# A two-layer graph network kernel: the rows that no edge reaches go to the output by copies and accumulating DMAs

**Profiler page.** One profiled execution on the slowest core, in us unless ns is written; L12 is line 12 of the kernel. 1 busy time (PEld: TensorE's weight loads), 2 busy tenths in 40 slices (PEclk: granted clock), 3 DMA queues, 4 the chain that ended last, 5 costly groups with the idle time before them and its releaser, 6 DMA issues. The chain is left out here.

```text
span 751.5 us, 9436 instructions
## 1 busy us (share of the span) xinstructions
PE 504.5 (67%) x2180; PEld 284.0 (38%) x2180; DVE 477.3 (64%) x1170; ACT 285.2 (38%) x449; POOL 384.6 (51%) x466
## 2 busy tenths in 40 slices
PE   5788344654565713446614457999999999999972
PEld 2745233443443511223302233444444444444431
DVE  8667555535566664557755455777777787788750
ACT  1725222222222552548941222435444443444300
POOL 2434646664455563554348776445555554555210
PEclk9989566677577765557866679999999999999996
DMA  6566687786977656896642332212121112111000
GB/s 186 192 198 200 199 226 259 169 156 98 256 185 210 144 103 261 235 307 216 217 151 77 108 114 77 60 44 58 44 74 44 57 55 61 44 57 58 22 24 9
DMA packets 47415, 98.76 MB, mean 131 GB/s; under 512 B 20463, under 2 KB 21379, under 8 KB 46606
## 3 DMA queue, kind: packets, MB, share of 16 engines
q1 hardware_dynamic: 31394, 62.05, 28.9%
q0 software_dynamic: 16000, 36.47, 16.8%
HBM read 62.50 MB, written 41.54 MB: 138 GB/s over the span
## 5 line engine op out<-in xcount | busy, mean ns | idle before, releaser
L873 PE MATMUL bank<-WT,hT 128*128 128x512 f16 x480 | 114.1, 389 | 0.0
L932 PE MATMUL bank<-WA,base 128*128 128x512 f32 x160 | 75.6, 616 | 15.2 <-DVE base L1299 14.5
L854 PE MATMUL bank<-Pt,mask 128*128 128x512 f32 x40 | 33.6, 935 | 53.1 <-DVE Pt L1156 22.1
L873 PEld LDWEIGHTS bank<-WT,hT 128*128 128x128 f16 x480 | 46.6, 100 | 50.9 <-issue 4.9
L478 POOL DMA_INDIRECT xg<-x_dram,idx_all x40 | 45.6, 1140 | 35.3 <-POOL idx_all L493 31.6
L330 DVE TENSOR_TENSOR base<-base,bo_rot 128x1024 f32<-128x1024 f32 (+1 forms) x28 | 33.2, 1187 | 46.8 <-DMA base<-x_dram 46.8
L873 PE MATMUL bank<-WT,M 128*128 128x512 f16 x240 | 56.0, 384 | 0.0
L827 PE MATMUL bank<-ident,hd 128*128 128x128 f32 x20 | 7.9, 396 | 71.0 <-DVE hd L1057 71.0
L572 POOL TENSOR_TENSOR WT<-WT,bo_sb 128x512 f32<-128x512 f32 x20 | 25.2, 1262 | 58.9 <-issue 44.7
L932 PEld LDWEIGHTS bank<-WA,base 128*128 128x128 f32 x160 | 29.5, 195 | 50.6 <-issue 30.1
L1043 DVE BATCH_NORM_STATS2 st<-xg 128x6 f32<-128x512 f32 x20 | 13.8, 692 | 49.6 <-DMA xg<-x_dram,idx_all 49.6
(11 more groups left out here) (251 smaller groups left out, 1453.3 us busy)
## 6 DMA issues: line engine op xcount, KB each, us to landing
base<-x_dram SPq DMA_DIRECT2D x39, 512.0 KB, 4.9
out_dram<-base SPq DMA_DIRECT2D x39, 512.0 KB, 6.0
Pt<-psort_scratch SPq DMA_DIRECT2D x20, 256.0 KB, 3.7
x1c_scratch<-XO SPq DMA_DIRECT2D x20, 256.0 KB, 2.4
XO<-drec_scratch SPq DMA_DIRECT2D x1, 2542.0 KB, 13.7
XO<-skey_scratch SPq DMA_DIRECT2D x1, 1271.0 KB, 14.8
WA<-wq_dram SPq DMA_DIRECT2D x1, 1024.0 KB, 9.6
WA<-wk_dram SPq DMA_DIRECT2D x1, 1024.0 KB, 6.9
```

Of the source, the lines that this page charges most:

```text
L854: eng.matmul(banks[q][:, :], mask[q][:, :], Pt[q][:, :], start=True, stop=True).then_inc(bp_cum, 1)
L873: last = eng.matmul(bank[:, :], h_parts[:, a, k * C:(k + 1) * C], w_parts[:, w, c, k, :], start=(k == 0 and i == 0), stop=(k == 3 and i == 2))
L932: last = eng.matmul(banks[7][:, :], oT[b][:, k * C:(k + 1) * C], wo_sb[:, k, :], start=(k == 0), stop=(k == 3))
```

**Timings so far.**

- median of 3 runs: 748.91 us
- span of the profiled execution: 751.5 us
- PE / DVE / ACT / POOL busy: 504.5 / 477.3 / 285.2 / 384.6 us
- DMA packets: 98.76 MB
- HBM read / written: 62.50 / 41.54 MB
- DVE L330 (chunk addition), 28 times: 33.2 us busy, 1187 ns each, 46.8 us idle before it
- POOL L330, 12 times: 28.1 us busy, 2348 ns each
- chunk load, from issue to landing: 4.9 us median
- chunk store, from issue to landing: 6.0 us median
- DMA share in slices of 40 us from 80 us: 0.80, 0.73, 0.78, 0.77, 0.58, 0.81, 0.79, 0.49

**Reference program.**

```python
# x: 10000 x 512, 2500 edges (src, dst)
h = relu(layernorm(x))
x = x + L0(h, src, dst, edge_attr_20, edge_weight, edge_attr_3)   # messages, segment sum by src
h = relu(layernorm(x))
x = x + L1(h, (src, dst), Wq, bq, Wkv, bkv, Wo, bo)   # attention over edges, by dst
# L1 ends with: o @ Wo.T + bo
return x
```

**Change tried.** The chunks in SBUF, their loads, additions and stores are gone. SyncE issues 20 memory-to-memory copies (512 rows of x to the same rows of `out`, the last one 272) one after the other at the start. In steps 1 to 9 of stage A GpSimd issues 20 DMAs, two or three to a step, whose source is `bo_sb`, repeated over rows, and which accumulate into `out`; each waits for the copies of its group of four. In stage C the scatters to `out` wait for all of them. Stage A of GpSimd runs its first 10 steps unrolled as before, stage B the same number.

```diff
+ROWS_A_COPY = 4 * P
+def copied_rows(c):
+    return min(ROWS_A_COPY, N - c * ROWS_A_COPY)
...
@@ SyncE, ahead of stage A
-            base_load(0, 0)
-            base_load(1, 1)
-            base_store(0, 0, g_base, 1)
-            with eng.Fori(0, (FIRST - 2) // 2) as k:
-                for b in range(2):
-                    base_load(2 * k + 2 + b, b)
-                    base_store(2 * k + 1 + b, 1 - b, g_base, 2 * k + 2 + b)
+            for c in range(NT):
+                rows = bass.ds(c * ROWS_A_COPY, copied_rows(c))
+                eng.dma_start(out[rows, :].rearrange("(p k) d -> p (k d)", p=16),
+                              x[rows, :].rearrange("(p k) d -> p (k d)", p=16)).then_inc(d_copy[c // 4], 16)
@@ SyncE, stage A
-                if real(tau):
-                    base_load(FIRST + tau, b)
-                if isinstance(tau, int) and tau == 0:
-                    base_store(FIRST - 1, 1, g_base, FIRST)
-                elif real(tau - 1):
-                    base_store(FIRST + tau - 1, 1 - b, v_base, tau)
@@ SyncE, stage B
-                if isinstance(tau, int) and 0 <= tau - 2 < REST:
-                    base_load(FIRST + NT + tau - 2, b)
-                if isinstance(tau, int) and 0 <= tau - 3 < REST:
-                    base_store(FIRST + NT + tau - 3, 1 - b, v_base, NT + tau - 2)
@@ GpSimd, ahead of stage A
-            with eng.Fori(0, FIRST // 2) as k:
-                for b in range(2):
-                    add_bias(eng, 2 * k + b, b, g_base)
@@ GpSimd, stage A, behind the gather of the step
+                if isinstance(tau, int) and 1 <= tau < PEEL_A + 4:
+                    for c in spread(tau - 1, PEEL_A + 3):
+                        eng.wait_ge(d_copy[c // 4], 64)
+                        n = copied_rows(c)
+                        p = P if n == ROWS_A_COPY else 16
+                        rows = out[bass.ds(c * ROWS_A_COPY, n), :].rearrange("(p k) d -> p k d", p=p)
+                        eng.dma_start(rows, bo_sb[0:p, :].unsqueeze(1).broadcast_to([p, n // p, D]),
+                                      accum_op=ALU.add).then_inc(d_add, 16)
@@ GpSimd, stage C, ahead of the first scatters to out
+                    eng.wait_ge(d_add, 16 * NT)
@@ VectorE, stage A
-                if real(tau):
-                    add_bias(eng, FIRST + tau, b, v_base)
@@ VectorE, stage B
-                if isinstance(tau, int) and 0 <= tau - 2 < REST:
-                    add_bias(eng, FIRST + NT + tau - 2, b, v_base)
```

More of the change, by code:

```diff
@@ L73, in sent_with @@
     return NT * (step - 1) // (PEEL - 1), NT * step // (PEEL - 1)
-def chunk_width(c):
-    return FLAT - c * CH if isinstance(c, int) and c == NCH - 1 else CH
+def copied_rows(c):
+    return min(ROWS_A_COPY, N - c * ROWS_A_COPY)
 def over_tiles(eng, lag, step, peel=PEEL):
@@ L112, in gnn_kernel @@
     SCALE = 1.0 / math.sqrt(DH)
-    x_flat = x.rearrange("n d -> (n d)").rearrange("(p f) -> p f", p=P)
-    out_flat = out.rearrange("n d -> (n d)").rearrange("(p f) -> p f", p=P)
     ctx = ExitStack()
@@ L155, in gnn_kernel @@
         bq_sb, bk_sb, bv_sb, bo_sb = (sb(n, [P, D]) for n in ("bq_sb", "bk_sb", "bv_sb", "bo_sb"))
-        bo_rot = sb("bo_rot", [P, D])
         key_row = sb("key_row", [P, EP])
@@ L201, in gnn_kernel @@
         xg = pair("xg", [P, D])
-        base = pair("base", [P, CH + 2 * H])
+        base = pair("base", [P, 2 * D + 2 * H])
         qk, hs_o = sb("qk", [P, 2, D]), sb("hs_o", [P, 4, D])
@@ L291, in gnn_kernel @@
             sem(n) for n in ("p_pre", "v_hid", "s_soft", "p_filt", "s_filt"))
-        base_in, base_out, v_base, g_base = sems("base_in"), sems("base_out"), sem("v_base"), sem("g_base")
+        d_copy, d_add = [sem(f"d_copy{c}") for c in range(5)], sem("d_add")
         a_x = sems("a_x")
@@ L320, in gnn_kernel @@
                 "vs carry vw cum den o oTp oTs yp yv yg").split())
[L322 to L331, removed]
         def high_rows(eng, s):
@@ L362, in _ @@
             eng.dma_start(w1s_sb[:, :, :], w1s).then_inc(d_wl0, 16)
-            eng.dma_start(bo_rot[:, :], bass.AP(bo2.tensor, 0, [[0, P // 8], [D // 8, 8], [1, D]]))\
-               .then_inc(d_bias, 16)
             eng.wait_ge(g_const, 8)
@@ L380, in sorted_columns @@
                            .then_inc(s, 16)
[L382 to L390, removed]
-            base_load(0, 0)
-            base_load(1, 1)
-            base_store(0, 0, g_base, 1)
-            with eng.Fori(0, (FIRST - 2) // 2) as k:
-                for b in range(2):
-                    base_load(2 * k + 2 + b, b)
-                    base_store(2 * k + 1 + b, 1 - b, g_base, 2 * k + 2 + b)
-            def step_a(tau, b):
-                if real(tau):
-                    base_load(FIRST + tau, b)
-                if isinstance(tau, int) and tau == 0:
-                    base_store(FIRST - 1, 1, g_base, FIRST)
-                elif real(tau - 1):
-                    base_store(FIRST + tau - 1, 1 - b, v_base, tau)
+            for c in range(NT):
+                rows = bass.ds(c * ROWS_A_COPY, copied_rows(c))
+                eng.dma_start(out[rows, :].rearrange("(p k) d -> p (k d)", p=16),
+                              x[rows, :].rearrange("(p k) d -> p (k d)", p=16)).then_inc(d_copy[c // 4], 16)
+            def step_a(tau, b):
                 if isinstance(tau, int) and tau in (2, 4, 6):
@@ L420, in step_a @@
                     eng.dma_start(src_keys, bass.AP(skey.tensor, 0, [[0, P], [1, KW + 1]])).then_inc(d_sk, 16)
-            over_tiles(eng, 2, step_a, PEEL_A + 6)
+            for tau in range(PEEL_A + 6):
+                step_a(tau, tau % 2)
             for b in range(2):
@@ L450, in step_b @@
                     eng.dma_start(x1c[bass.ds(P * t, P), :], XO[:, t, :]).then_inc(b_x1c[b], 16)
-            over_tiles(eng, 4, step_b, REST + 4)
+            over_tiles(eng, 4, step_b, 6)
             for b in range(2):
-                eng.wait_ge(base_out[b], 8 * NCH)
                 eng.wait_ge(b_x1c[b], 8 * NT)
@@ L502, in _ @@
             eng.wait_ge(d_init, 64)
-            eng.wait_ge(d_bias, 80)
-            with eng.Fori(0, FIRST // 2) as k:
-                for b in range(2):
-                    add_bias(eng, 2 * k + b, b, g_base)
+            eng.wait_ge(d_bias, 64)
             for s in sorts:
@@ L539, in step_b @@
                     gather(xg[b][:, :], x, pick("xb", tau, b, sx_i, [b_x]), N, b_x[b])
-                for t in spread(tau, REST + 2):
+                for t in spread(tau, 10):
                     scatter(table, srow_i[:, t:t + 1], slot_i[:, t:t + 1], N, g_table)
-            over_tiles(eng, 2, step_b, REST + 2)
+            over_tiles(eng, 2, step_b, 10)
             eng.wait_ge(v_sorted, 2)
@@ L578, in step_c @@
                     for q in range(2):
-                        eng.wait_ge(base_out[q], 8 * NCH)
                         eng.memset(va[q][:, D:D + H], 1.0).then_inc(g_ones, 1)
@@ L1184, in step_b @@
                                              ALU.mult, ALU.add).then_inc(bv_s1, 1)
-                if isinstance(tau, int) and 0 <= tau - 2 < REST:
-                    add_bias(eng, FIRST + NT + tau - 2, b, v_base)
-            over_tiles(eng, 4, step_b, REST + 2)
+            over_tiles(eng, 4, step_b, 10)
             eng.tensor_tensor(same[:, 1:KW + 1], dk_f[0:H, 1:KW + 1], dk_f[0:H, 0:KW], ALU.is_equal)
```

**Effect.** The kernel now needs 1.8% more time.

The changed kernel takes 763.8 us (median of 4 runs, 762.21 to 765.97) against 748.5 us before; the ratio is 1.0185, with a 95% interval of 1.0147 to 1.0224. The two chips differ by 1% for the kernel before, so sizes are compared within one chip.

What follows compares the result with a forecast made beforehand. The third stage, at TensorE's time per tile, sets the end; the change acts on the two stages ahead. Terms of -23, -22, +23 and +12 us gave about -10 us: 739 us, range 712 to 785 us.

Steps and rivals of the forecast that it cites:

- GpSimd's time: First stage, GpSimd's queue: issuing 20 accumulating DMAs may cost 1.14 us each, as an indirect one does, 23 us added.
- the bytes: First stage: each 1 MB accumulation takes 5.5 us including reading what it adds to, 110 us in all, some hidden.
- what was removed: Chunk loads, additions and stores gone: some 23 us off the second stage and 22 us off the first, 45 us saved.
- The hiding: First stage: some of the 110 us of accumulations is hidden, leaving perhaps 12 us beyond the issue cost.
- the 12 us: First stage: gathers held up behind the accumulations add perhaps 12 us beyond the issue cost.
- an extra read: Accumulations in the first stage must also read what they add to: 5.5 us each instead of 3.7 us.
- The stated way to the other side: Accumulations at half rate or worse, 7.4 us each, 148 us: first stage grows about 70 us, kernel 775 us; slower 0.32.
- 23 us into the second stage: Second stage: about seven tiles fall from 6.8 to near 3.5 us without chunks in the load queue, some 23 us off.
- the 22 forecast: First stage: without VectorE's chunk waits and additions, 2 us a tile off the last 11 tiles, 22 us.
- The copies: Hardware queue at 286 GB/s: 20.5 MB of plain copies take about 72 us, mostly under the sorting before the first stage.

**Why the prediction was wrong.**

**The outcome and its main cause.** The forecast was 739 us, about 10 us faster; the kernel became 1.9% slower (763.8 against 748.5 us). The main cause is the 20 accumulating DMAs on GpSimd's queue: on one chip the kernel takes 756.0 us before, 714.5 us with the memory-to-memory copies and no accumulations, and 767.6 us with them. They cost 53.1 us, more than the 41.5 us that the rest of the change brings. The 53.1 us have two parts of about the same size, GpSimd's time for issuing them and the bytes that they move. The parts are taken in this order, time first and bytes on top; no run shows what the bytes of accumulations would cost if GpSimd's time were free.

**First part, GpSimd's time: priced rightly.** The prediction took 1.14 us an issue, 23 us in all. With each accumulation cut to 64 bytes a row, and so nearly without bytes, the kernel took 740.3 us, 25.8 us over none. With no transfer at all but 20 additions of 1.3 us on GpSimd that nothing reads it took 738.4 us, 23.9 us over none. GpSimd was busy for 25.6 us with the 20 accumulations. Its list of indirect DMAs sets the pace of the later of these steps: in the 64-byte kernel it ran from one gather to the next, 11.66 us, without waiting for another engine. The Trainium skill, "DMA: Bandwidth & Descriptors", section "SWDGE vs HWDGE vs iDMA", says that a DMA that accumulates can be issued by GpSimd only; no run here tried another engine.

**Second part, the bytes: this is the step that failed.** The prediction took 5.5 us for each accumulation of 1 MB, 110 us in all, and let all but 12 us of it hide, a figure that it gave without working. The bytes cost 27.3 us instead (767.6 less 740.3), and these 15.3 us are most of the 21.6 us by which the whole sum was off on this chip (10 us gained as forecast, 11.6 us lost as measured); 2.8 us are in GpSimd's time and 3.5 us in what was removed. The rate was nearly right: the packets of GpSimd's queue filled 32.8% of a 769.9 us execution against 18.2% of a 713.4 us one without accumulations, so 122.7 us for 20.5 MB, an estimate of 6.0 us per MB, in which gathers that were slowed down are counted too. The hiding was wrong. Even if spread evenly, 110 us of transfers do not fit beside the work that was there: tiles 0 to 10 of stage A took 83.9 us without accumulations and 107.3 us with 64-byte ones. With whole ones they took 142.4 us, and from 80 to 170 us the DMA share was 1.14, against 0.40 without them. The loss is largest where the steps are short. Two accumulations a step are 12 us of work for the DMA engines by the estimate above, and tiles 2 to 5 of stage A, which need no scatter of results yet, pass every 5 to 10 us without them. There the gathers, which share the engines, landed after 21.6 us instead of 4.9 us (medians from 72 to 200 us), and tiles 0 to 5 took 67.4 us instead of 30.6, of which GpSimd's time explains only 7. In tiles 5 to 10 a step is long already through GpSimd's list, and the bytes add little: 75.0 us in one execution and 69.3 in another of the same kernel, against 69.4 us with 64-byte rows. So the term that failed is the 12 us: the transfers were never laid against the length of the steps into which they go.

**The accumulation costs more than the plain write.** The same rows written plainly on the same queue left the kernel at 734.2 us, 33.4 us faster, and the packets took 61.9 us (26.1% of 734.5 us, less 129.8 us), 3.0 us per MB against 6.0. The Trainium skill, "Collectives: The Full Stack", section "The bandwidth ceiling: the fold count and why AG ≠ RS ≠ AR", says of the reducing step of a collective that it is slower because the add needs two source reads, not because the adding takes cycles. The packet time on GpSimd's queue agrees with half the rate. The read itself no row shows: HBM read is 62.24 MB with the accumulations and without. Nor do the packets: accumulations add 10,320, plain writes 5,328 on GpSimd's queue and 10,320 on SyncE's. There the plain writes took 85.6 us (30.1% of 729.9 us, less 18.8% of 713.4 us), 4.2 us per MB, though in part beside the copies. So the accumulation costs between 1.4 and 2 times the plain write, by which of the two it is held against. The prediction had expected an extra read and priced it at half as much again (3.7 to 5.5 us).

**The stated way to the other side** was an accumulation at 7.4 us, half the rate of the plain transfers before, a first stage longer by 70 us and 775 us in the end. The kernel came nearer to that time than to the forecast, but with 6.0 us an accumulation and 53.1 us for all of them: the rate of the forecast was enough for the loss.

**What was removed: right in its sum, wrong in its parts, which is luck.** The prediction took 45 us off; the copies without accumulations gave 41.5 us. The parts below set executions on two chips side by side. It put 23 us into the second stage, since tiles took 6.8 us while chunks flowed and 3.1 us after. The second stage and the stretch before the third gave 10.4 us: with the chunks gone a tile still took 5.0 us, and in the same steps GpSimd issues a gather and two scatters to the table per tile, 4.7 us from one gather to the next, which no run varied. The faster tiles were those after the table scatters as well as after the chunks, and the prediction gave the whole difference to the chunks. In stage A, tiles 10 to 19 gave 13.7 us against the 22 forecast; without accumulations tiles 0 to 10 gain 12.1 us more (96.0 us before, 83.9), which the prediction had not counted, and the start of stage A comes 3.9 us earlier.

**The copies** were predicted at 72 us, under the sorting. The last one, issued at 23.5 us, landed 56.3 us later, at 79.8 us; the first was issued at 11.3 us, so 68.5 us for 20.5 MB. This was right, but for the last 9 us, which fall into the first stage.

**What stays open.** Whether the gathers suffer from standing behind accumulations in one queue or from sharing the engines is not separated for accumulations. Plain writes point to the sharing: on SyncE's queue they still cost 17.2 us over none, on GpSimd's 19.7 us, though those on SyncE's began earlier. With them the two parts do not add up: their 15.6 us of issuing on GpSimd went with no more than 2.5 us of difference. The Trainium skill, "DMA: Bandwidth & Descriptors", section "Issuing engines are not separate DMA queues", says that DMAs of all issuing engines run on the same 16 engines and interleave; the 2.5 us between the two queues agree.

**What to carry to other kernels.**

Before work is moved from an idle-looking engine to DMAs, price it twice: the issuing engine's own list of work in the steps where the issues stand, and the engines' time against the length of those very steps, not their average. GpSimd's busy share of 48% of the span hid that its list of work set the length of whole steps (11.66 us from gather to gather, with short accumulations as with additions in their place). On the same queue an accumulation took twice the DMA time (6.0 against 3.0 us per MB) and 1.6 times the issue time (1.28 against 0.78 us) of a plain write of the same bytes. When two things end at the same tile, the faster rate after it can belong to both, and only removing one tells them apart.

**What the runs showed of the hardware that was not expected.**

- A DMA of 512 rows keeps GpSimd busy for 0.78 us as a plain write and for 1.28 us as an accumulation (15.6 and 25.6 us for 20). With 64 bytes a row the 20 accumulations take 25.7 us, so the issue does not go with the bytes.
- The same plain writes of 20.5 MB are 5,328 packets on GpSimd's queue and 10,320 on SyncE's.
- The profile's count of memory traffic shows no read for the accumulation: 62.24 MB read with 20.5 MB accumulated (62.02 MB written), and 62.24 MB without (41.54 MB written).
- The DMA share of a window can read over 1: 1.14 from 80 to 170 us with accumulations, at 214 GB/s, and 1.06 with plain writes on SyncE's queue at 272 GB/s. It is not a measure of how much was moved. Without accumulations or writes it is 0.40 at 95 GB/s.

```profile
80.00:170.00 90.00, 24.95 (x93) 18.63 (x93) 18.39 (x64) 12.07 (x28) 46.23 (x58) 0.62 1.14 214
80.00:170.00 90.00, 47.43 (x199) 35.09 (x198) 39.01 (x134) 25.10 (x58) 55.14 (x85) 0.73 0.40 95
```

These are the windows of the changed kernel, measured again, and of the kernel without accumulations; the columns are the busy time of PE, PEld, DVE, ACT and POOL with their counts, the granted clock, the DMA share and GB/s.
